# First residual of a cross-attention and mixture-of-experts block: GpSimd's two passes moved into VectorE's additions

## The chip, the cores and the metric

The kernel runs on one core of a Trainium2 chip. The engines are named as in the profile: PE is TensorE (PEld its weight loads), DVE is VectorE, ACT is ScalarE, POOL is GpSimd, SP is SyncE. Each engine works through its own queue in order, and they wait for one another on semaphores. The metric is the device time of one execution in microseconds (us).

## The reference

`x` is 4 batches of 512 rows with 512 values. For each batch an adjacency of 512 x 512 is learned from a context of 512 x 128, and added to `x` together with a share of the normalized `x`. The sum goes through a mixture of 16 experts (two for each row) with one shared expert.

```python
sim = jnp.einsum('bhnd,bhmd->bnm', Q, K) / (jnp.sqrt(jnp.float32(d)) * H)
k = max(1, int(n * TOP_K_RATIO))                       # 153 of 512
threshold = jax.lax.top_k(sim, k)[0][:, :, -1:]
A_learned = jax.nn.sigmoid(sim) * (sim >= threshold)
A_learned = (A_learned + jnp.swapaxes(A_learned, -1, -2)) * 0.5
gamma = jax.nn.sigmoid(gamma_raw)
attn = (1.0 - gamma) * layernorm(x) + gamma * A_learned
x = x + attn                                            # the first residual
x = x + ffn(layernorm(x))                               # 16 experts, top 2, and a shared one
```

With the layer norm's mean and variance of a row, the first residual is `x * (1 + a) - mean * a + A + A^T`, where `a = (1 - gamma) / sqrt(var + eps)` and `A` is the masked sigmoid times gamma / 2. All data are float32; the large products are made of three passes on parts ("hi" and "lo") of each operand.

## The kernel before

The four batches are called 0 to 3 here. Tiles hold 128 rows, so a batch has four tiles (`NT`), numbered `j`. The order of work on each engine is written out by hand; there is no planner. Behind the four batches comes the loop over the 16 experts, from about 288 us on.

The front of a batch goes like this. TensorE computes `sim` (`attention`), and VectorE searches for the threshold of each row in four rounds (`search`) and then exactly (`threshold`); ScalarE counts for half of the tiles. ScalarE writes tanh(sim / 2) into `adj` (`tanhs`), and GpSimd turns it into the sigmoid times gamma / 2 (`sigmoids`, L1297). `adjacency` on VectorE masks the four tiles of `adj` (L1023). TensorE transposes `adj` in 16 pieces (`turn_adjacency`, L402), four for each tile `i`, into the two PSUM banks t0 and t1 by turns: tile 2 needs t0 free again, tile 3 needs t1.

The first residual is put together in place in `x_sb[b]`. GpSimd's `base` has two parts: first small operations on [128, 4] (L1308 to L1312, the factor `ln_mul` = 1 + a and the addend `ln_add` from the row sums that ScalarE made), then four scalings, `x_sb = x_sb * ln_mul + ln_add` (L1314). GpSimd's `add_adjacency` adds the masked tile (L1321). VectorE's `residual` adds the transposed tile out of PSUM (L1037), which frees the bank, and takes the statistics of the sum (L1032). The moment `x_moment[..., 0, :]` is the negative mean.

Then GpSimd's `normed` makes the normalized rows `xn` from it (L1334), TensorE transposes them, ScalarE and VectorE write the parts `xT_hi` and `xT_lo` (L1145), and TensorE computes the gate and the shared expert, in two halves of 256 rows (n = 2b and 2b + 1) for each batch.

What else is in GpSimd's queue near these places:

- `shared_low`: the low parts of the shared expert's three weight matrices, 1408 and 1536 elements per partition (L1284). The first stands right behind batch 0's `add_adjacency` and waits for ScalarE's high part (L617).
- `hidden_values`: products and low parts of the shared expert's hidden values (L1360, L1353), with `sigmoids` of the next batch between them.
- `scores`: two small operations for the gate (L1343, L1344).
- `add_residual`: two additions of `x_sb` to the shared expert's result (L1372), each once ScalarE has copied its half of `y_sb` (L625). The first pair of a batch stands right behind `add_adjacency` of the next batch.
- `spread`: a square root that VectorE's next search waits for (L1290).

## Time and profile before

| | |
|---|---|
| runs | 517.38, 511.7, 510.67 us |
| median | 511.7 us |
| span of the profiled execution | 514.3 us |
| its own time, with what lies around the span | not shown on the page; of the three runs only 517.38 us can hold the span |
| TensorE busy | 407.5 us (79%), 2720 matmuls |
| VectorE busy | 338.2 us (66%), 846 instructions |
| ScalarE busy | 282.6 us (55%), 523 instructions |
| GpSimd busy | 247.0 us (48%), 250 instructions |
| chain that ended last | PE 56%; DVE 26%; ACT 5%; issue 4%; POOL 4%; DMA 3% |

The page cuts the span into 40 slices of 12.9 us and gives each engine's busy share in tenths:

```profile
PE   6024168496987979788965799999999999999990
DVE  1788589788878798886184366666666666666610
POOL 2048845718556494863339315445444444434322
```

The last 18 or so slices are the expert loop, where TensorE stands at 9 throughout. Ahead of it VectorE is the fullest engine in most slices, and TensorE has low ones: those are the places where a batch's residual is put together. The chain is followed back from the last instruction: at each step to what released it. The times of instructions in the rows below count from the start of the span, and one of several alike that follow each other are merged with their number (x4).

### The profile page before, as it was taken

How to read it: one execution, taken by the hardware profiler on the slowest of the kernel's cores; microseconds unless marked ns; L12 is line 12 of the kernel's file. 1: busy time of each engine (PE TensorE's matmuls, PEld its weight loads, DVE VectorE, ACT ScalarE, POOL GpSimd, SP SyncE). 2: the span in 40 equal slices, each digit the busy share in tenths (PEclk: the TensorE clock that was granted, in tenths of full speed). 3: DMA queues.
4: the chain of work that ended last, by engine and by line, in shares of the span. 5: the costliest groups of instructions: out<-in, count | busy, mean ns of one | idle time of the engine just before them, and what ended most of it. 6: DMA issues, size and time to landing. Idle time of an engine off the chain costs nothing.

```text
span 514.3 us, 8147 instructions
## 1 busy us (share of the span) xinstructions
PE 407.5 (79%) x2720; PEld 353.4 (69%) x2720; DVE 338.2 (66%) x846; ACT 282.6 (55%) x523; POOL 247.0 (48%) x250
## 2 busy tenths in 40 slices
PE   6024168496987979788965799999999999999990
PEld 2012147364874868677864799999999999999980
DVE  1788589788878798886184366666666666666610
ACT  4474548655268645432851366666666666666630
POOL 2048845718556494863339315445444444434322
PEclk9757569699697989798989699999999999999995
DMA  7400240010701020005107558998988888888533
GB/s 249 137 0 1 82 160 1 1 43 1 225 1 41 2 105 21 21 22 185 52 2 223 207 141 237 254 249 234 255 241 233 248 236 248 243 243 246 94 41 41
DMA packets 26702, 67.70 MB, mean 132 GB/s; under 512 B 3280, under 2 KB 3536, under 8 KB 26672
## 3 DMA queue, kind: packets, MB, share of 16 engines
q1 hardware_dynamic: 19504, 50.58, 29.6%
q0 software_dynamic: 7168, 16.78, 16.5%
q8 instruction: 12, 0.20, 0.2%
q14 instruction: 18, 0.15, 0.1%
HBM read 50.57 MB, written 16.78 MB: 131 GB/s over the span
## 4 chain that ended last, share of the span: by engine, by line
PE 56%; DVE 26%; ACT 5%; issue 4%; POOL 4%; DMA 3%; DVEq 0%; POOLq 0%; SPq 0%; ACTq 0%
PE gu_bank L418 11%; PE gu_bank L419 11%; PE gu_bank L420 11%; PE y_bank L418 5%; PE y_bank L420 4%; PE y_bank L419 4%; DVE adj L1023 4%; PE bank_t L407 4%; DVE above L851 3%; PE bank_t L402 2%; PE bank_s L467 2%; DVE below L964 1%; DMA xn<-xn_rows,slot_token 1%; DVE x_sb L1037 1%; ACT signs L633 1%
## 5 line engine op out<-in xcount | busy, mean ns | idle before, releaser
L418 PE MATMUL gu_bank<-xT_hi,w_hi 128*128 128x256 f32 (+1 forms) x576 | 162.9, 283 | 1.5 <-DVE xT_lo L1145 1.5
L419 PE MATMUL gu_bank<-xT_lo,w_hi 128*128 128x256 f32 (+1 forms) x576 | 161.3, 280 | 0.0
L420 PE MATMUL gu_bank<-xT_hi,w_lo 128*128 128x256 f32 (+1 forms) x576 | 161.1, 280 | 0.0
L1395 POOL DMA_INDIRECT out<-y_sb,slot_token x32 | 54.9, 1716 | 122.8 <-DMA out<-y_sb,slot_token 102.0
L1158 DVE TENSOR_TENSOR w_lo<-w_raw,w_hi 128x1408 fp32r<-128x1408 f32 (+1 forms) x48 | 80.4, 1677 | 43.5 <-ACT w_hi L617 43.3
L418 PEld LDWEIGHTS gu_bank<-xT_hi,w_hi 128*128 128x128 f32 (+1 forms) x576 | 105.2, 183 | 3.3 <-issue 2.4
L419 PEld LDWEIGHTS gu_bank<-xT_lo,w_hi 128*128 128x128 f32 (+1 forms) x576 | 105.2, 183 | 1.2 <-issue 0.5
L420 PEld LDWEIGHTS gu_bank<-xT_hi,w_lo 128*128 128x128 f32 (+1 forms) x576 | 105.1, 182 | 0.0
L617 ACT ACTIVATE w_hi<-w_raw 128x1408 fp32r<-128x1408 f32 (+1 forms) x51 | 71.5, 1410 | 0.2 <-issue 0.2
L594 ACT ACTIVATE silu_g<-gu_bank 128x256 f32<-128x256 f32 (+1 forms) x72 | 27.6, 383 | 70.1 <-PE gu_bank L420 69.8
L418 PE MATMUL y_bank<-w_hi,hidden_hi 128*128 128x512 f32 x144 | 59.4, 413 | 7.8 <-POOL hidden_lo L1353 7.8
L407 PE MATMUL bank_t<-ident,xn 128*128 128x128 f32 x192 | 31.3, 312 | 32.8 <-POOL xn L1334 18.2
L420 PE MATMUL y_bank<-w_hi,hidden_lo 128*128 128x512 f32 x144 | 56.6, 393 | 0.0
L419 PE MATMUL y_bank<-w_lo,hidden_hi 128*128 128x512 f32 x144 | 56.5, 393 | 0.0
L407 PEld LDWEIGHTS bank_t<-ident,xn 128*128 128x128 f32 x192 | 25.1, 160 | 37.3 <-POOL xn L1334 22.1
L1383 POOL DMA_INDIRECT xn<-xn_rows,slot_token x32 | 39.3, 1228 | 13.8 <-issue 8.2
L610 ACT ACTIVATE hidden_hi<-hidden 128x256 fp32r<-128x256 f32 (+1 forms) x72 | 29.7, 412 | 28.8 <-DVE hidden L1216 23.2
L1360 POOL TENSOR_TENSOR hidden<-silu_g,up_u 128x256 f32<-128x256 f32 (+1 forms) x24 | 19.2, 802 | 51.8 <-ACT up_u L604 51.8
L1145 DVE TENSOR_TENSOR xT_lo<-bank_t,xT_hi 128x512 fp32r<-128x512 f32 x48 | 31.1, 687 | 18.4 <-ACT xT_hi L754 9.5
L418 PEld LDWEIGHTS y_bank<-w_hi,hidden_hi 128*128 128x128 f32 x144 | 27.1, 188 | 17.0 <-POOL hidden_lo L1353 11.8
L1222 DVE TENSOR_TENSOR hidden_lo<-hidden,hidden_hi 128x256 fp32r<-128x256 f32 (+1 forms) x48 | 20.4, 425 | 27.8 <-ACT hidden_hi L610 27.8
L644 ACT ACTIVATE signs<-sim,probe 128x512 bf16<-128x512 f32 x32 | 22.8, 715 | 26.4 <-DVEq L846 15.1
(174 smaller groups left out, 715.2 us busy)
## 6 DMA issues: line engine op xcount, KB each, us to landing
w_raw<-in_W1T SPq DMA_DIRECT2D x16, 704.0 KB, 4.6
w_raw<-in_W3T SPq DMA_DIRECT2D x16, 704.0 KB, 4.7
w_raw<-in_W2T SPq DMA_DIRECT2D x16, 512.0 KB, 4.0
x_sb<-in_x SPq DMA_DIRECT2D x4, 1024.0 KB, 6.9
xn_rows<-xn SPq DMA_DIRECT2D x4, 1024.0 KB, 8.1
out<-y_sb SPq DMA_DIRECT2D x8, 512.0 KB, 3.1
w_raw<-in_W2T SPq DMA_DIRECT2D x16, 192.0 KB, 4.3
ctx_sb<-in_ctxT SPq DMA_DIRECT2D x4, 256.0 KB, 3.7
```

Of the source, the lines that this page charges most:

```text
L407: last = nc.tensor.transpose(dst[:, c * P:(c + 1) * P], src[:, c * P:(c + 1) * P], ident[:, :])
L418: nc.tensor.matmul(dst, w[0], v[0], start=first, stop=False)
L419: nc.tensor.matmul(dst, w[0], v[1], start=False, stop=False)
L420: return nc.tensor.matmul(dst, w[1], v[0], start=False, stop=last)
L594: nc.scalar.activation(silu_g[0:rows, m, :], gu_bank[m][0:rows, 0:CAP], ACT.Silu).then_inc(silu_ready, 1)
L610: nc.scalar.activation(hidden_hi[0:rows, m, :], hidden[0:rows, m, :], ACT.Copy).then_inc(h_hi_ready, 1)
L617: nc.scalar.activation(hi[:, :, :], raw[:, :, :], ACT.Copy).then_inc(ready, 1)
L644: last = nc.scalar.activation(signs[:, j % 2, :], sim[b % 2][:, j, :], ACT.Sign, scale=-1.0, bias=probe[:, 0, j:j + 1], accum_out=probe[:, ...
L1145: nc.vector.tensor_tensor(lo, which[:, :].rearrange("p (c t) -> p c t", c=DK), hi.bitcast(F32), ALU.subtract).then_inc(free, 1)
L1158: nc.vector.tensor_tensor(lo[:, :, :], raw[:, :, :], hi[:, :, :].bitcast(F32), ALU.subtract).then_inc(w_split, 1)
L1383: nc.gpsimd.indirect_dma_start(out=x_slots[r][:, a, :], out_offset=None, in_=xn_rows[:, :], in_offset=bass.IndirectOffsetOnAxis(ap=slot_to ...
L1395: nc.gpsimd.indirect_dma_start(out=out_rows[:, :], out_offset=bass.IndirectOffsetOnAxis(ap=slot_token[:, at:at + 1], axis=0), in_=y_sb[e % ...
```

## The change

- `base` on GpSimd keeps its small operations. The addend goes to a tile of its own, `base_add`, and the four scalings (L1314) are gone. Behind the small operations it sets a new semaphore, `base_ready`.
- `add_adjacency` on GpSimd is gone (L1321), all four batches.
- `adjacency` on VectorE gets, behind the four mask operations, a wait for `base_ready` and four operations `x_sb = x_sb * ln_mul + adj`, one for each tile, which set `adj_added`.
- `residual` on VectorE adds `base_add` in the same operation as the transposed tile: `x_sb = (x_sb + base_add) + adjT`.

```diff
--- before.py
+++ after.py
@@ -199,6 +199,7 @@
         ln_a = sb("ln_a", [P, NT])
         ln_mul = sb("ln_mul", [P, NT])
         ln_add = sb("ln_add", [P, NT])
+        base_add = sb("base_add", [P, NT])
         xn = sb("xn", [P, NT, D])
         xT_hi = [sb(f"xT_hi{r}", [P, DK, CAP], F32R) for r in range(2)]
         xT_lo = [sb(f"xT_lo{r}", [P, DK, CAP], F32R) for r in range(2)]
@@ -256,6 +257,7 @@
         sim_ready, tanh_ready = sem("sim_ready"), sem("tanh_ready")
         sim_stats, std_ready = sem("sim_stats"), sem("std_ready")
         sig_ready, adj_ready, adj_added = sem("sig_ready"), sem("adj_ready"), sem("adj_added")
+        base_ready = sem("base_ready")
         probe_ready, signs_ready = sem("probe_ready"), sem("signs_ready")
         x_stats = sem("x_stats")
         x1_stats, xn_ready, xn_stored = sem("x1_stats"), sem("xn_ready"), sem("xn_stored")
@@ -1022,6 +1024,12 @@
                 for j in range(NT):
                     nc.vector.scalar_tensor_tensor(out=adj[:, j, :], in0=sim[b % 2][:, j, :], scalar=thr[:, j:j + 1],
                                                    in1=adj[:, j, :], op0=ALU.is_ge, op1=ALU.mult).then_inc(adj_ready, 1)
+                dve.wait_ge(base_ready, b + 1)
+                for j in range(NT):
+
+                    dve.wait_ge(adj_ready, NT * b + j + 1)
+                    nc.vector.scalar_tensor_tensor(out=x_sb[b][:, j, :], in0=x_sb[b][:, j, :], scalar=ln_mul[:, j:j + 1],
+                                                   in1=adj[:, j, :], op0=ALU.mult, op1=ALU.add).then_inc(adj_added, 1)
 
             def residual(b):
 
@@ -1034,7 +1042,8 @@
                 for j in range(NT):
                     dve.wait_ge(adj_added, NT * b + j + 1)
                     src, free = given(("adjT", b, j))
-                    nc.vector.tensor_tensor(x_sb[b][:, j, :], x_sb[b][:, j, :], src[:, :], ALU.add).then_inc(free, 1)
+                    nc.vector.scalar_tensor_tensor(out=x_sb[b][:, j, :], in0=x_sb[b][:, j, :], scalar=base_add[:, j:j + 1],
+                                                   in1=src[:, :], op0=ALU.add, op1=ALU.add).then_inc(free, 1)
                     if j:
                         behind(j - 1)
                 aggregate(behind(NT - 1), mv_y, x1_stats)
@@ -1308,18 +1317,9 @@
                 chained(nc.gpsimd.tensor_scalar(x_var[:, :], x_moment[:, b % 2, 1, :], 1.0 / D, 0.0, ALU.mult, ALU.add))
                 rstd(x_var[:, :])
                 chained(nc.gpsimd.tensor_scalar(ln_a[:, :], ln_a[:, :], gamma_c[:, 2:3], 1.0, ALU.mult, ALU.mult))
-                nc.gpsimd.tensor_tensor(ln_add[:, :], x_moment[:, b % 2, 0, :], ln_a[:, :], ALU.mult)
+                nc.gpsimd.tensor_tensor(base_add[:, :], x_moment[:, b % 2, 0, :], ln_a[:, :], ALU.mult)
                 chained(nc.gpsimd.tensor_scalar(ln_mul[:, :], ln_a[:, :], 1.0, 1.0, ALU.mult, ALU.add))
-                for j in range(NT):
-                    last = nc.gpsimd.tensor_scalar(x_sb[b][:, j, :], x_sb[b][:, j, :], ln_mul[:, j:j + 1],
-                                                   ln_add[:, j:j + 1], ALU.mult, ALU.add)
-                chained(last)
-
-            def add_adjacency(b):
-                for j in range(NT):
-                    pool.wait_ge(adj_ready, NT * b + j + 1)
-                    nc.gpsimd.tensor_tensor(x_sb[b][:, j, :], x_sb[b][:, j, :], adj[:, j, :],
-                                            ALU.add).then_inc(adj_added, 1)
+                pool.sem_inc(base_ready, 1)
 
             def normed(b):
 
@@ -1403,7 +1403,6 @@
             spread(0)
             sigmoids(0)
             base(0)
-            add_adjacency(0)
             shared_low((0,))
             spread(1)
             shared_low((1,))
@@ -1417,8 +1416,6 @@
                 hidden_values(2 * b, b + 1 if more else None)
                 if more:
                     scores(b)
-                if more:
-                    add_adjacency(b + 1)
                 add_residual(2 * b)
                 if b + 2 < B:
                     spread(b + 2)
```

VectorE's queue at a batch's residual, before (x_sb is the running sum, bank_t the transposed tile in PSUM, bn the statistics):

```order
L1023 SCALAR_TENSOR_TENSOR adj<-sim,thr,adj 128x512 x4
L1037 TENSOR_TENSOR x_sb<-x_sb,bank_t 128x512 x2
L1032 BN_STATS bn<-x_sb 128x6
L1037 TENSOR_TENSOR x_sb<-x_sb,bank_t 128x512
L1032 BN_STATS bn<-x_sb 128x6
L1037 TENSOR_TENSOR x_sb<-x_sb,bank_t 128x512
L1032 BN_STATS bn<-x_sb 128x6 x2
```

and now:

```order
L1025 SCALAR_TENSOR_TENSOR adj<-sim,thr,adj 128x512 x4
L1031 SCALAR_TENSOR_TENSOR x_sb<-x_sb,ln_mul,adj 128x512 x4
L1045 SCALAR_TENSOR_TENSOR x_sb<-x_sb,base_add,bank_t 128x512 x2
L1040 BN_STATS bn<-x_sb 128x6
L1045 SCALAR_TENSOR_TENSOR x_sb<-x_sb,base_add,bank_t 128x512
L1040 BN_STATS bn<-x_sb 128x6
L1045 SCALAR_TENSOR_TENSOR x_sb<-x_sb,base_add,bank_t 128x512
L1040 BN_STATS bn<-x_sb 128x6 x2
```

Four operations have come in between the mask and the first addition out of PSUM, and the additions have changed their form.

GpSimd's queue from batch 0's small operations on, before (w_lo<-w_raw,w_hi is the subtraction of `shared_low`):

```order
L1312 TENSOR_SCALAR ln_mul<-ln_a 128x4
L1314 TENSOR_SCALAR x_sb<-x_sb,ln_mul,ln_add 128x512 x4
L1321 TENSOR_TENSOR x_sb<-x_sb,adj 128x512 x4
L1284 TENSOR_TENSOR w_lo<-w_raw,w_hi 128x1408
L1290 TENSOR_TENSOR std_s<-mv_s,half_power 128x4
```

and now:

```order
L1320 TENSOR_TENSOR base_add<-x_moment,ln_a 128x4
L1321 TENSOR_SCALAR ln_mul<-ln_a 128x4
L1293 TENSOR_TENSOR w_lo<-w_raw,w_hi 128x1408
L1299 TENSOR_TENSOR std_s<-mv_s,half_power 128x4
L1293 TENSOR_TENSOR w_lo<-w_raw,w_hi 128x1408
```

The first weight subtraction now stands right behind the small operations. (L1321 is another line in the changed kernel than before; where the text names a line of GpSimd without more, it is that of the kernel before.)

GpSimd's queue from the scores of batch 0 on, before:

```order
L1343 TENSOR_SCALAR score<-logit 128x64
L1344 TENSOR_TENSOR score<-score,soft 128x64
L1321 TENSOR_TENSOR x_sb<-x_sb,adj 128x512 x4
L1372 TENSOR_TENSOR y_sb<-y_sb,x_sb 128x512 x2
L1290 TENSOR_TENSOR std_s<-mv_s,half_power 128x4
```

and now:

```order
L1343 TENSOR_SCALAR score<-logit 128x64
L1344 TENSOR_TENSOR score<-score,soft 128x64
L1372 TENSOR_TENSOR y_sb<-y_sb,x_sb 128x512 x2
L1299 TENSOR_TENSOR std_s<-mv_s,half_power 128x4
```

The additions of y and x follow the scores directly.

## Rows read from the trace of the kernel before

**Rows 1.** stretches: us, busy us (instructions) by engine, granted clock, DMA share, GB/s

```profile
93.00:106.00 13.00, 6.89 (x21) 4.28 (x22) 10.87 (x18) 7.82 (x21) 8.75 (x6) 0.61 0.11 41
106.00:152.00 46.00, 39.38 (x246) 32.46 (x244) 36.54 (x143) 23.88 (x52) 25.23 (x34) 0.89 0.20 64
...
288.00:500.00 212.00, 212.00 (x1560) 199.77 (x1560) 128.38 (x171) 127.57 (x202) 85.74 (x58) 0.99 0.80 215
```

**Rows 2.** chain of waits: start us, us on it, engine, output, line

```profile
...
39.33 4.84 DVE adj L1023 x4
...
206.59 4.32 DVE adj L1023 x4
...
```

**Rows 3.** timeline, batch 1's mask: start us, us, what, count, [idle <-releaser]

```profile
93.44 1.41 DVE L1023 SCALAR_TENSOR_TENSOR adj<-sim,thr,adj 128x512 f32<-128x512 f32 x2 [1.24 <-issue]
```

**Rows 4.** timeline, GpSimd and VectorE, behind it

```profile
94.27 1.71 POOL L1321 TENSOR_TENSOR x_sb<-x_sb,adj 128x512 f32<-128x512 f32 x1 [3.12 <-DVE adj L1023]
...
94.77 1.75 DVE L1023 SCALAR_TENSOR_TENSOR adj<-sim,thr,adj 128x512 f32<-128x512 f32 x1
...
100.52 1.27 POOL L1372 TENSOR_TENSOR y_sb<-y_sb,x_sb 128x512 f32<-128x512 f32 x1
```

**Rows 5.** timeline, GpSimd and VectorE, from 53.5 us

```profile
53.53 3.15 POOL L1284 TENSOR_TENSOR w_lo<-w_raw,w_hi 128x1408 fp32r<-128x1408 f32 x1
53.59 3.10 DVE L841 SCALAR_TENSOR_TENSOR probe<-std_s,mv_s 128x4 f32<-128x4 f32 x1 [1.19 <-POOL std_s L1290]
```

**Rows 6.** timeline, batch 0's additions out of PSUM, GpSimd beside them

```profile
44.98 1.29 DVE L1037 TENSOR_TENSOR x_sb<-x_sb,bank_t 128x512 f32<-128x512 f32 x2 [0.82 <-PE bank_t L402]
...
46.49 3.17 POOL L1284 TENSOR_TENSOR w_lo<-w_raw,w_hi 128x1408 fp32r<-128x1408 f32 x1
...
46.95 0.69 DVE L1037 TENSOR_TENSOR x_sb<-x_sb,bank_t 128x512 f32<-128x512 f32 x1
```

**Rows 7.** timeline, GpSimd and VectorE, batch 1's scaling and the search beside it

```profile
67.76 3.05 POOL L1314 TENSOR_SCALAR x_sb<-x_sb,ln_mul,ln_add 128x512 f32<-128x512 f32 x4
...
67.96 0.60 DVE L855 TENSOR_SCALAR probe<-probe 128x2 f32<-128x2 f32 x1
...
70.23 0.59 DVE L884 TENSOR_TENSOR step_a<-bracket 128x4 f32<-128x4 f32 x1
...
71.85 0.69 DVE L1145 TENSOR_TENSOR xT_lo<-bank_t,xT_hi 128x512 fp32r<-128x512 f32 x1 [0.22 <-DVE probe L890]
...
74.50 0.17 DVE L855 TENSOR_SCALAR probe<-probe 128x2 f32<-128x2 f32 x1
```

**Rows 8.** timeline, ScalarE, the high part of the first shared weight

```profile
41.73 1.38 ACT L617 ACTIVATE w_hi<-w_raw 128x1408 fp32r<-128x1408 f32 x1 [0.17 <-issue]
```

**Rows 9.** timeline, ScalarE, the first of batch 2's two copies of y

```profile
155.88 0.58 ACT L625 ACTIVATE y_sb<-y_bank 128x512 f32<-128x512 f32 x1
```

**Rows 10.** timeline, VectorE, masks of batches 2 and 3 with their waits

```profile
151.98 2.63 DVE L1023 SCALAR_TENSOR_TENSOR adj<-sim,thr,adj 128x512 f32<-128x512 f32 x3 [3.47 <-POOL adj L1297]
...
206.59 1.20 DVE L1023 SCALAR_TENSOR_TENSOR adj<-sim,thr,adj 128x512 f32<-128x512 f32 x1 [2.33 <-POOL adj L1297]
```

**Rows 11.** timeline, batch 1: both copies of y, and the fourth mask operation

```profile
92.96 1.07 ACT L625 ACTIVATE y_sb<-y_bank 128x512 f32<-128x512 f32 x2
...
96.45 1.75 DVE L1023 SCALAR_TENSOR_TENSOR adj<-sim,thr,adj 128x512 f32<-128x512 f32 x1
```

**Rows 12.** timeline, VectorE, the first addition out of PSUM in batches 1 and 2

```profile
99.47 0.69 DVE L1037 TENSOR_TENSOR x_sb<-x_sb,bank_t 128x512 f32<-128x512 f32 x1 [1.28 <-PE bank_t L402]
...
157.56 0.69 DVE L1037 TENSOR_TENSOR x_sb<-x_sb,bank_t 128x512 f32<-128x512 f32 x1 [1.27 <-PE bank_t L402]
```

**Rows 13.** timeline, batch 3: the first copy of y, and the gate behind the transposes

```profile
210.49 0.58 ACT L625 ACTIVATE y_sb<-y_bank 128x512 f32<-128x512 f32 x1
...
214.53 0.56 PE L418 MATMUL gu_bank<-xT_hi,w_hi 128*128 128x256 f32 x1
...
216.36 0.28 PE L420 MATMUL gu_bank<-xT_hi,w_lo 128*128 128x256 f32 x1
```

## The prediction

> **What bounds the kernel now.** I read the stretches first. From 288 us on TensorE is busy all the time, at a granted clock of 0.99 [rows 1]: that is the expert loop, which the change doesn't touch. So whatever the change does happens ahead of about 230 us and reaches the end as a shift. In that front the chain of waits walks along VectorE in every batch: mask (L1023), transposes, additions, statistics, then the next search. The mask of each of the four batches stands on the chain with 4.3 to 4.8 us for four instructions [rows 2]. In the stretch around one, VectorE is busy 10.9 of 13 us and TensorE 6.9 [rows 1]; VectorE is what one waits for.
>
> Then I read single instructions. Two facts carry the sum.
>
> First, the price of a two-input VectorE operation on 512 elements. Two back to back take 1.41 us [rows 3], and one takes about 0.74, so each further one adds 0.67 us. The same instruction takes 1.75 us when GpSimd's addition of x and the mask (L1321) runs, and that takes 1.71 us then [rows 4], where a GpSimd addition of this size with nothing in its way has 1.27 us (L1372) [rows 4]. The two take turns, about 1.67 us a pair. The extreme case: an operation of VectorE on four elements takes 3.10 us beneath a weight subtraction of 3.15 us on GpSimd [rows 5]. So a two-input VectorE operation waits out the whole GpSimd instruction, however long. VectorE's addition of the transposed tile out of PSUM (L1037) keeps its 0.69 us within such a subtraction [rows 6]: it doesn't wait.
>
> Second, what GpSimd's first removed pass (L1314, 3.05 us for four) blocks today. Batch 1's lies at 67.76 us beside the small steps of VectorE's search. Four of those take 0.59 to 0.62 us, the first at 67.96 and the last at 70.23 us [rows 7], where such a step has 0.17 us one round later [rows 7].
>
> **The change, part by part.** VectorE gets 16 new two-input operations, four per batch, directly behind the mask, and its four additions out of PSUM become a form with a scalar per partition. GpSimd loses 16 scalings and 16 additions. The rest of its queue keeps its order, so what stood behind them can start earlier, and that is where the trouble lies.
>
> *Batch 0.* GpSimd's additions no longer beset the mask. It starts at 39.33 us [rows 2] and needs four steps of 0.67 us, to 42.01; the four new operations would last to 44.69. But GpSimd, now free, goes on to the first weight subtraction as soon as ScalarE's high part is there. ScalarE starts that at 41.73 us and takes 1.38 us [rows 8], and GpSimd needs some 0.08 us to see a semaphore (the first mask operation ends near 94.19 us, GpSimd starts at 94.27 [rows 3, 4]): 43.2 us. The second new operation holds until 43.35; then GpSimd has its 3.1 us, the third waits until about 46.5, and the fourth is through at 47.8. Today the addition of the transposed tile starts at 44.98 us [rows 6]. The spacing behind it stays, since the second pair of transposes waits for the first additions in both kernels. Cost: 47.85 - 44.98 = **+2.9 us**. Behind the additions on VectorE stand the statistics of batch 1; for these GpSimd's root, and with it ScalarE's counting, waits, so all of it shifts.
>
> *The scaling at 67.76 us.* VectorE comes to the second pair of xT_lo (L1145, 71.85 us) straight from the search; its releaser is VectorE's own step [rows 7], and TensorE waits for that pair. Four steps lose 0.60 - 0.16 us each: **-1.8 us**. The scalings of batches 2 and 3 lie ahead of a wait: VectorE is idle for 3.47 and 2.33 us before those masks, until GpSimd has the sigmoids [rows 10]. They give nothing.
>
> *Batch 1.* GpSimd now goes from the scores straight to adding y and x (L1372), once ScalarE has copied y: two copies take 1.07 us from 92.96 us [rows 11], one 0.58 [rows 9]. It arrives at 93.6 us, within the first mask operation, and its two additions block the second and third, just as L1321 does now. The mask is complete at 98.2 us, as today [rows 11]. The new operations then run free, to 100.8 us, where the addition starts at 99.47 today, held until then by the transposes [rows 12]. **+1.35 us**.
>
> *Batch 2.* The first three mask operations take what they take now, 2.63 us from 151.98 [rows 10]. The fourth begins at 154.54 and is free this time. New operations are due at 155.21, 155.88, 156.55 and 157.22 us. GpSimd's two additions of y arrive at 155.88 + 0.58 + 0.08 = 156.54 us [rows 9]: a dead heat with the third. If GpSimd wins, two of the four wait, 1.0 us each, and the addition starts at 159.9 us; if VectorE wins, one waits, 158.95. Today it is 157.56 [rows 12]. That is +2.4 or +1.4 us; I take the middle, **+1.9 us**. The Trainium skill (SBUF — State Buffer, section Who interferes with whom) states that the order of issue decides which of the two is blocked, and not the shape of the operation. By that rule the sum would be 0.5 us more or less here, and it gives no third value.
>
> *Batch 3* has the same spacing: the mask at 206.59, y at 210.49 us [rows 2, 13], 3.90 us apart as in batch 2. Here the path goes by TensorE: its second pair of transposes waits until the first additions have freed the banks, and the shared expert's gate follows at 214.53 us [rows 13]. The first pair can begin 1.1 us earlier, which frees nothing. **+1.9 us** again, with the same two ends.
>
> *The new addition out of PSUM.* The trace doesn't have this form. Its nearest rows are L1037, 0.69 us with one input in PSUM [rows 6], and L1023, 0.74 us with both in SBUF and a scalar [rows 3]. I take L1037's, as it shares the PSUM input: 0 us. At most it is 0.05 us x 16 = 0.8 us; nothing makes it cheaper.
>
> **Sum:** 2.9 - 1.8 + 1.35 + 1.9 + 1.9 = +6.25 us. The profiled execution's span is 514.3 us; what lies around it isn't shown, and of the three times only 517.38 us can hold it, 3.1 us more. The median, 511.7 us, is 2.6 us below that span, so I put the difference on the median: **518.0 us**, 1.2% more. What a measurement of this kernel can tell from no change is about 2%, 10.2 us.
>
> **The rivals.** *Nothing collides, and the change gains.* All eight two-input operations of a batch run free. The addition starts in batch 0 at 44.75 instead of 44.98 us (-0.2), in batch 1 at 98.85 instead of 99.47 (-0.6), in batches 2 and 3 at 157.9 instead of 157.56 (+0.35 each), and the search keeps its 1.8 us: -1.9 us, 509.8 us. For it: what besets the mask today does go. Against it: the subtraction's input is there at 43.1 us, and [rows 5] shows what it then does. The Trainium skill (GPSIMD Engine Reference, section 3.1) has an addition on GpSimd at 1.96 times VectorE's time; by it, moving the work is a gain. Here it is 1.27 to 0.74 us [rows 3, 4], but GpSimd's time lies beside the transposes and VectorE's on the path. 12%.
>
> *TensorE's clock makes it slower by over 2%.* Between the two pairs of transposes TensorE will wait 2 to 3.5 us where it hardly waits now. Already the stretch of batch 1's mask has a mean grant of 0.61, the next 0.89 [rows 1], and the gate behind batch 3's transposes begins at the lower level (1.2 GHz): eight matmuls take the 1.83 us from 214.53 to 216.36 [rows 13], 0.23 us each, where the expert loop has 212 us for 1560, 0.14 us each [rows 1]. A gate and up has 72 of them. If the lower level lasts on, each costs 0.09 us more. From 45 such matmuls over the batches on, the loss is over 4 us more and the whole over 10.2 us; with all 72 of batches 2 and 3 it is +13, 531 us, with half of them 525 us. For it: the new waits. Against it: TensorE already waits before those transposes, and comes back within eight. 12%.
>
> The rest, 76%, is my forecast's mechanism within its bounds: both heats won, 2.9 - 1.8 + 1.35 + 1.4 + 1.4 = +5.25 us; both lost and the dearer form, 2.9 - 1.8 + 1.35 + 2.4 + 2.4 + 0.8 = +8.05 us; and 1.8 us lower if the collision in batch 0 is only half as long.
>
> **How the numbers follow.** The forecast's own range is +3.5 to +8.5 us, 515 to 520 us. For eight in ten I reach into the near parts of both rivals: 512.5 to 522.5 us. Faster by over 2% would need -10.2 us, for which the trace has no place: 2%. Slower by over 2% is the clock and what adds to it: 13%. Within 2%: 85%.
>
> **What would show it.** In the new profile: batch 0's third new operation at 3.5 us or more, beneath the subtraction that starts at 43.4 us; the first addition out of PSUM near 47.8 us; the four search steps back at 0.17 us; batch 1's mask still 4.8 us long and its new operations at 0.74; in batches 2 and 3 one or two new operations at 1.75 us, and the additions 1.4 to 2.4 us later behind the mask's start than now. It is wrong if the new operations are free in batch 0, if GpSimd's additions of y come elsewhere, or if far more than eight matmuls of a gate are slow. The expert loop has to keep its length.

## The result: 2.9% slower, outside the predicted range

| | before | changed |
|---|---|---|
| runs, us | 517.38, 511.7, 510.67, 511.24 | 528.05, 528.35, 528.73, 527.12 |
| median, us | 511.5 | 528.2 |
| ratio, 95% interval | | 1.029 [1.023, 1.035] |
| span of the profiled execution, us | 514.3 | 526.3 |
| TensorE's mean granted clock | 0.889 | 0.887 |

The forecast was 518.0 us, within 512.5 to 522.5 us. The change costs about 16.7 us by the medians, where the sum said 6.25. The two profiled executions are only 12.0 us apart, as that of the kernel before was its slowest (517.38 us). The page of the changed kernel begins with busy time, share and instructions of each engine:

```profile
PE 419.1 (80%) x2720; PEld 361.4 (69%) x2720; DVE 345.4 (66%) x862; ACT 282.5 (54%) x523; POOL 219.9 (42%) x218
...
PE   6114178396977978788976799999999999999990
...
DVE  0798689878879797974284366666666666666610
...
POOL 2032825218352564353329315454544544444222
```

GpSimd lost its 32 instructions and 27 us of work, VectorE has 16 more and 7 us. But TensorE, with the same 2720 matmuls, is busy 419.1 instead of 407.5 us. That is the first sign that VectorE's front is not all.

The second is the expert loop. Its stretch of 212 us, behind its start as in [rows 1] (columns as there):

```profile
295.00:507.00 212.00, 212.00 (x1531) 199.85 (x1531) 126.99 (x169) 126.48 (x198) 90.96 (x58) 0.99 0.82 214
```

TensorE does 1531 matmuls there instead of 1560 [rows 1], at the same granted clock of 0.99. The same is seen in the two copies of y that end each expert on ScalarE. These are the first and the last pair of all sixteen, first of the kernel before, then of the changed one (timeline: start, us, what):

```profile
302.33 1.30 ACT L788 ACTIVATE y_sb<-y_bank,table 128x512 f32<-128x512 f32 x2 [1.18 <-PE y_bank L420]
...
499.77 1.31 ACT L788 ACTIVATE y_sb<-y_bank,table 128x512 f32<-128x512 f32 x2 [2.23 <-DMA out<-y_sb,slot_token]
```

```profile
309.52 1.30 ACT L790 ACTIVATE y_sb<-y_bank,table 128x512 f32<-128x512 f32 x2 [1.33 <-PE y_bank L422]
...
511.99 1.32 ACT L790 ACTIVATE y_sb<-y_bank,table 128x512 f32<-128x512 f32 x2 [2.27 <-PE y_bank L422]
```

Fifteen experts take 197.44 us before, 13.16 each, and 202.47 us now, 13.50 each: **+5.0 us in a part where no instruction was changed**. The first pair comes 7.2 us later. Together that is 12.2 us; what lies behind the last pair is 0.2 us shorter, which gives the 12.0 us between the spans.

Now the front. Batch 0 on VectorE and GpSimd:

```profile
41.23 2.74 DVE L1025 SCALAR_TENSOR_TENSOR adj<-sim,thr,adj 128x512 f32<-128x512 f32 x4 [1.56 <-issue]
43.89 2.73 DVE L1031 SCALAR_TENSOR_TENSOR x_sb<-x_sb,ln_mul,adj 128x512 f32<-128x512 f32 x4
46.54 1.40 DVE L1045 SCALAR_TENSOR_TENSOR x_sb<-x_sb,base_add,bank_t 128x512 f32<-128x512 f32 x2
```

```profile
45.91 3.76 POOL L1293 TENSOR_TENSOR w_lo<-w_raw,w_hi 128x1408 fp32r<-128x1408 f32 x1 [7.53 <-ACT w_hi L619]
```

and ScalarE's high part, which the subtraction waits for:

```profile
44.45 4.02 ACT L619 ACTIVATE w_hi<-w_raw 128x1408 fp32r<-128x1408 f32 x3 [0.17 <-issue]
```

All four new operations are free: four in 2.73 us. GpSimd's weight subtraction comes within the fourth, waits for it, and then lies beside the additions out of PSUM, which don't wait. Batches 1 and 2 on VectorE and GpSimd:

```profile
93.74 4.76 DVE L1025 SCALAR_TENSOR_TENSOR adj<-sim,thr,adj 128x512 f32<-128x512 f32 x4 [1.23 <-issue]
98.43 2.73 DVE L1031 SCALAR_TENSOR_TENSOR x_sb<-x_sb,ln_mul,adj 128x512 f32<-128x512 f32 x4
101.08 1.39 DVE L1045 SCALAR_TENSOR_TENSOR x_sb<-x_sb,base_add,bank_t 128x512 f32<-128x512 f32 x2
...
152.63 3.30 DVE L1025 SCALAR_TENSOR_TENSOR adj<-sim,thr,adj 128x512 f32<-128x512 f32 x4 [2.65 <-POOL adj L1306]
155.85 3.74 DVE L1031 SCALAR_TENSOR_TENSOR x_sb<-x_sb,ln_mul,adj 128x512 f32<-128x512 f32 x4
159.52 1.39 DVE L1045 SCALAR_TENSOR_TENSOR x_sb<-x_sb,base_add,bank_t 128x512 f32<-128x512 f32 x2
```

```profile
93.94 3.35 POOL L1372 TENSOR_TENSOR y_sb<-y_sb,x_sb 128x512 f32<-128x512 f32 x2 [2.47 <-ACT y_sb L627]
...
157.19 3.54 POOL L1372 TENSOR_TENSOR y_sb<-y_sb,x_sb 128x512 f32<-128x512 f32 x2 [2.47 <-ACT y_sb L627]
```

In batch 1 GpSimd's additions of y and x hold the mask at 4.76 us. In batch 2 they hold one new operation (four in 3.74 instead of 2.73 us). Batch 3 looks the same (VectorE, then GpSimd's sigmoids and what follows them):

```profile
210.56 2.81 DVE L1025 SCALAR_TENSOR_TENSOR adj<-sim,thr,adj 128x512 f32<-128x512 f32 x4 [3.50 <-POOL adj L1306]
213.29 3.73 DVE L1031 SCALAR_TENSOR_TENSOR x_sb<-x_sb,ln_mul,adj 128x512 f32<-128x512 f32 x4
216.95 1.39 DVE L1045 SCALAR_TENSOR_TENSOR x_sb<-x_sb,base_add,bank_t 128x512 f32<-128x512 f32 x2
```

```profile
207.71 1.99 POOL L1306 TENSOR_SCALAR adj<-adj,gamma_c 128x2048 f32<-128x2048 f32 x1
209.67 0.71 POOL L1353 TENSOR_TENSOR hidden_lo<-hidden,hidden_hi 96x256 fp32r<-96x256 f32 x1
```

The mask starts 0.86 us behind the end of the sigmoids (209.70). Behind that batch's residual TensorE goes on to gate and up of the shared expert; these are the first matmul and the 19th and 20th, and the stretch up to the 19th with its granted clock (columns as in [rows 1]):

```profile
219.36 0.56 PE L420 MATMUL gu_bank<-xT_hi,w_hi 128*128 128x256 f32 x1
...
223.34 0.37 PE L420 MATMUL gu_bank<-xT_hi,w_hi 128*128 128x256 f32 x1
223.55 0.28 PE L421 MATMUL gu_bank<-xT_lo,w_hi 128*128 128x256 f32 x1
```

```profile
219.36:223.34 3.98, 3.98 (x20) 3.98 (x19) 3.75 (x11) 0.00 (x0) 0.00 (x0) 0.50 0.28 104
```

So 19 matmuls run at the lower level (a grant of 0.50), 0.21 us each, where the kernel before has eight [rows 13]. The search's blocked steps, last, where [rows 7] has 0.59 us for the same step_a:

```profile
70.42 0.16 DVE L886 TENSOR_TENSOR step_a<-bracket 128x4 f32<-128x4 f32 x1
...
71.61 1.29 DVE L1154 TENSOR_TENSOR xT_lo<-bank_t,xT_hi 128x512 fp32r<-128x512 f32 x2 [0.22 <-DVE probe L892]
```

Two theories for two halves: the loop is slower because `base_add` moved the tiles behind it, and the front is slower by VectorE's added work and by what it collides with.

### The profile page after: what moved, and what is told of

It is laid out like the page before. It is cut to its first block, busy times and chain, and to the rows that moved or that the text cites. A ratio compares the mean times of both kernels' runs of the same rounds, so it can differ in the third digit from the quotient of the medians.

```text
span 526.3 us, 8138 instructions
## 1 busy us (share of the span) xinstructions
PE 419.1 (80%) x2720; PEld 361.4 (69%) x2720; DVE 345.4 (66%) x862; ACT 282.5 (54%) x523; POOL 219.9 (42%) x218
## 4 chain that ended last, share of the span: by engine, by line
PE 62%; DVE 20%; ACT 5%; issue 4%; POOL 4%; DMA 3%; DVEq 0%; POOLq 0%; SPq 0%; ACTq 0%
PE gu_bank L422 12%; PE gu_bank L420 12%; PE gu_bank L421 12%; PE y_bank L420 4%; PE y_bank L422 4%; PE y_bank L421 4%; PE bank_t L409 4%; PE bank_t L395 3%; PE bank_s L469 2%; DVE adj L1025 2%; DVE x_sb L1031 2%; DVE below L966 1%; DVE x_sb L1045 1%; DVE above L853 1%; DMA xn<-xn_rows,slot_token 1%
## 5 line engine op out<-in xcount | busy, mean ns | idle before, releaser
L420 PE MATMUL gu_bank<-xT_hi,w_hi 128*128 128x256 f32 (+1 forms) x576 | 165.4, 287 | 1.5 <-DVE xT_lo L1154 1.5
L422 PE MATMUL gu_bank<-xT_hi,w_lo 128*128 128x256 f32 (+1 forms) x576 | 164.5, 286 | 0.0
L421 PE MATMUL gu_bank<-xT_lo,w_hi 128*128 128x256 f32 (+1 forms) x576 | 163.8, 284 | 0.0
L420 PEld LDWEIGHTS gu_bank<-xT_hi,w_hi 128*128 128x128 f32 (+1 forms) x576 | 106.5, 185 | 3.3 <-issue 2.4
L1383 POOL DMA_INDIRECT xn<-xn_rows,slot_token x32 | 45.6, 1425 | 13.4 <-issue 8.8
L395 PE MATMUL bank_t<-k_sb,q_sb 128*128 128x512 f32 x32 | 19.7, 765 | 23.7 <-ACT k_sb L573 23.7
```

The source lines that it names most:

```text
L395: nc.tensor.matmul(dst[:, :], q_sb[:, j * P:(j + 1) * P], k_sb[:, :], start=True, stop=True).then_inc(done, 1)
L420: nc.tensor.matmul(dst, w[0], v[0], start=first, stop=False)
L421: nc.tensor.matmul(dst, w[0], v[1], start=False, stop=False)
L422: return nc.tensor.matmul(dst, w[1], v[0], start=False, stop=last)
L1383: nc.gpsimd.indirect_dma_start(out=x_slots[r][:, a, :], out_offset=None, in_=xn_rows[:, :], in_offset=bass.IndirectOffsetOnAxis(ap=slot_to ...
```

## Experiments: the expert loop

All ratios are to the kernel before on the same chip, with the 95% interval. On these chips the kernel before itself ran from 508 to 528 us, so a ratio says more than a time.

**tile_only.** `base_add` (16 bytes per partition, which take 32) stands ahead of xn, xT_hi, xT_lo, hidden_hi, hidden_lo and y_sb. In the kernel before:

```diff
+        base_add = sb("base_add", [P, NT])
         xn = sb("xn", [P, NT, D])
```

> The kernel before with nothing new but the tile base_add, which no instruction uses. It moves everything allocated behind it (xn, xT_hi, xT_lo, hidden_hi, hidden_lo, y_sb) by 32 bytes per partition, from starts at multiples of 64 bytes to starts 32 bytes past one. Theory A (TensorE reads operands that start 32 bytes off a multiple of 64 more slowly): the gate and up matmuls of the expert loop come every 118 ns instead of 113.7 ns, an expert takes 13.56 instead of 13.2 us, and the whole is 6 to 8 us longer than before, 517.5 to 519.5 us. Theory B (the loop is slower for what the engines do or for where the program's instructions lie): no change, 511 to 512 us and 113.7 ns. Theory C (chance of one execution or one chip): 511 to 512 us as well, and the change itself would not show 118 ns again.

Measured: 520.9 us, ratio 1.015 [1.004, 1.026]. First and last expert:

```profile
302.59 1.31 ACT L789 ACTIVATE y_sb<-y_bank,table 128x512 f32<-128x512 f32 x2 [1.32 <-PE y_bank L421]
...
505.05 1.32 ACT L789 ACTIVATE y_sb<-y_bank,table 128x512 f32<-128x512 f32 x2 [2.27 <-PE y_bank L421]
```

13.50 us per expert: an unused tile has the whole loss of the loop. The start of the first pair, 302.59 against 302.33 us, says little, as it differs by more between executions (see below).

**tile_last.** The changed kernel, the tile behind everything else:

```diff
-        base_add = sb("base_add", [P, NT])
         xn = sb("xn", [P, NT, D])
...
         y_sb = [sb(f"y_sb{r}", [P, HALVES, D]) for r in range(2)]
+        base_add = sb("base_add", [P, NT])
```

> The changed kernel with base_add allocated last, behind y_sb, so that every other tile starts where it does in the kernel before. The instructions are the same. Theory A: the expert loop comes back to 13.2 us per expert and 113.7 ns per gate matmul; what is left is the front, and the time is 519 to 522 us (528.2 less 5.7 of the loop, less up to 2.5 in the shared expert). Theory B: 528 us, 118 ns. Theory C: the loop comes back here as well, but then the kernel with the tile alone is at 511 us.

Measured: 520.8 us, ratio 1.017 [1.008, 1.027].

```profile
306.88 1.30 ACT L790 ACTIVATE y_sb<-y_bank,table 128x512 f32<-128x512 f32 x2 [1.21 <-PE y_bank L422]
...
504.30 1.32 ACT L790 ACTIVATE y_sb<-y_bank,table 128x512 f32<-128x512 f32 x2 [2.23 <-DMA out<-y_sb,slot_token]
```

13.16 us per expert, as before. Theories B and C fall. The front's share stays: about 9 us (0.0173 x 514.85), within 4 and 14.

**xT_shifted** and **hidden_shifted.** 32 bytes ahead of the tiles of one kind in the kernel before, and 32 behind them. The tiles between the pads move by 32 bytes, and all that lies behind the second pad by 64:

```diff
+        pad_a = sb("pad_a", [P, NT])
         xT_hi = [sb(f"xT_hi{r}", [P, DK, CAP], F32R) for r in range(2)]
         xT_lo = [sb(f"xT_lo{r}", [P, DK, CAP], F32R) for r in range(2)]
+        pad_b = sb("pad_b", [P, NT])
```

> The kernel before with xT_hi and xT_lo alone 32 bytes further on (a pad before them and one behind them); xn, hidden_hi and hidden_lo start at multiples of 64 bytes as before. Theory A in the form that the moving operand counts: the gate and up matmuls take 118 ns, those of y stay at 235.2 ns, and nearly all of the loss of the tile alone is here, +5 to +7 us. In the form that the weight load counts (hidden is the stationary operand of y): no change here.

> The kernel before with hidden_hi and hidden_lo alone 32 bytes further on (they are loaded as weights for y). If the weight load counts: y's matmuls at 237.9 ns instead of 235.2 ns, 36 of them per expert and half, +1.5 to +2 us. If only the moving operand counts: no change, 511 to 512 us, and the 2.7 ns of y came from something else, such as xn or y_sb.

Measured: xT 1.019 [1.009, 1.029], hidden 1.002 [0.997, 1.008]. With xT moved:

```profile
300.61 1.30 ACT L790 ACTIVATE y_sb<-y_bank,table 128x512 f32<-128x512 f32 x2 [1.28 <-PE y_bank L422]
...
502.50 1.32 ACT L790 ACTIVATE y_sb<-y_bank,table 128x512 f32<-128x512 f32 x2 [2.22 <-PE y_bank L422]
```

13.46 us per expert; with hidden moved 13.19 us. It is xT, the moving operand of the gate and up matmuls; of the tiles that moved, these matmuls read no other. In the loop they come 4.2 ns later each, 0.30 us for the 72 of an expert.

**pad64.** To show that it is the start within 64 bytes, 64 unused bytes in the place of the 32:

```diff
+        pad_a = sb("pad_a", [P, 16])
         xn = sb("xn", [P, NT, D])
```

> The kernel before with an unused tile of 64 bytes per partition where base_add stood, so that xn, xT_hi, xT_lo and all behind them move on by 64 bytes and start at multiples of 64 again. Theory A (the start within 64 bytes counts): no change, 113.7 ns per gate matmul, ratio 0.995 to 1.005. Rival, any move of these tiles costs (what lies beside what, not the start): 118 ns and a ratio of 1.015, as with the 32 bytes.

Measured: 1.009 [1.005, 1.012], and

```profile
298.07 1.30 ACT L789 ACTIVATE y_sb<-y_bank,table 128x512 f32<-128x512 f32 x2 [1.30 <-PE y_bank L421]
...
501.78 1.32 ACT L789 ACTIVATE y_sb<-y_bank,table 128x512 f32<-128x512 f32 x2 [2.22 <-DMA out<-y_sb,slot_token]
```

13.58 us per expert. **My theory A fell in its form**: a start at a multiple of 64 is no protection. What the kernel before has is xT 64 bytes past a multiple of 128, and the weights, which TensorE loads meanwhile, at a multiple of 128. Two theories were left, D (the distance of 64 bytes between the two) and E (the place of xT). **all64** tells them apart by moving the weights too:

```diff
+        pad_a = sb("pad_a", [P, 16])
         raw_base = nc.sbuf_base
         w1_raw = sb("w1_raw", [P, DK, I])
```

> The kernel before with 64 unused bytes per partition ahead of the raw weights, so that the weights, xT, hidden and the rest behind them all move by 64 bytes: xT now starts at a multiple of 128, the weights 64 bytes past one. Theory D (distance: the moving operand and the weights loaded beside it must lie 64 bytes apart within 128): 113.7 ns per gate matmul, ratio 0.995 to 1.005. Theory E (place: xT itself must start 64 bytes past a multiple of 128): 118 ns, ratio 1.008 to 1.015.

Measured: 0.994 [0.988, 1.001].

```profile
301.99 1.30 ACT L789 ACTIVATE y_sb<-y_bank,table 128x512 f32<-128x512 f32 x2 [1.20 <-PE y_bank L421]
...
499.18 1.31 ACT L789 ACTIVATE y_sb<-y_bank,table 128x512 f32<-128x512 f32 x2 [2.23 <-DMA out<-y_sb,slot_token]
```

13.15 us per expert, with xT at a multiple of 128 as in pad64. E falls, D stands. **xT64**, **xT96** (the pads of xT_shifted with 16 and 16, or 24 and 8 elements, so that all behind them moves by 128 bytes) and **tile128** complete it; tile128 is the changed kernel with

```diff
         base_add = sb("base_add", [P, NT])
+        pad_a = sb("pad_a", [P, 24])
```

> The kernel before with xT_hi and xT_lo alone 64 bytes further on, at a multiple of 128 as the weights are. Both theories D and E: 118 ns per gate matmul, an expert 13.5 us. If it stays at 113.7 ns, the loss with the 64-byte tile came from xn, hidden or y_sb.

> The kernel before with xT_hi and xT_lo alone 96 bytes further on, 32 bytes past a multiple of 128. Both theories D and E: about 118 ns per gate matmul, as at 96 bytes past one. A theory in which only an overlap with the weights' own 64-byte half counts: halfway, 115 to 117 ns.

> The changed kernel with 96 unused bytes behind base_add, so that everything behind it moves by 128 bytes and keeps its place within 128. Theories D and E: 113.7 ns per gate matmul and 235.3 ns per matmul of y, ratio to the kernel before 1.014 to 1.020, as with the tile last. If moving by any amount costs: 118 ns, ratio 1.029.

| start within 128 bytes: xT / weights | kernel | us per expert |
|---|---|---|
| 64 / 0 | before, tile_last, hidden_shifted, tile128 | 13.16, 13.16, 13.19, 13.23 |
| 0 / 64 | all64 | 13.15 |
| 96 / 0 | tile_only, xT_shifted | 13.50, 13.46 |
| 0 / 0 | pad64, xT64 | 13.58, 13.55 |
| 32 / 0 | xT96 | 13.48 |

One execution each for xT64 (521.7 us) and xT96 (525.3 us); tile128 is at 1.020 [1.013, 1.027]. The loop was as D expected in all three; the matmuls of y in tile128 were not (238.2 ns instead of 235.2), which is most of its 0.07 us more per expert. The half-way value for xT96 did not come. xT64 and tile128 move what lies behind xT by the same 128 bytes and differ in where xT and xn stand: that leaves no other tile of the loop for the difference between them.

## Experiments: the front

**y_behind**, on tile_last. GpSimd's additions of y wait until VectorE's new operations are through:

```diff
+                if more:
+                    pool.wait_ge(adj_added, NT * (b + 2))
                 add_residual(2 * b)
```

> The changed kernel with base_add allocated last, and GpSimd's two additions of y (L1372) held until the four new operations of VectorE are through, so that they lie beside the additions out of PSUM, which wait for nobody. If these collisions are what the front lost: in batch 1 the mask is 2.7 us long instead of 4.8 and the first addition out of PSUM starts 5.4 us behind the mask's start instead of 7.3; in batches 2 and 3 it starts 5.4 to 5.8 us behind the end of the sigmoids instead of 6.9 and 7.3. Sum -2.0 - 1.3 - 1.5, so 4 to 5 us less than with the tile last alone, a ratio to the kernel before of 1.007 to 1.010. Rival, the new work of VectorE itself is the cost: the ratio stays at 1.017. Second rival, the held additions delay GpSimd's next work (the root that the next search waits for): over 1.017.

Measured: 1.006 [1.003, 1.010], 1.1% below tile_last. Batch 1:

```profile
91.56 2.74 DVE L1025 SCALAR_TENSOR_TENSOR adj<-sim,thr,adj 128x512 f32<-128x512 f32 x4 [1.24 <-issue]
94.22 2.73 DVE L1031 SCALAR_TENSOR_TENSOR x_sb<-x_sb,ln_mul,adj 128x512 f32<-128x512 f32 x4
96.87 1.40 DVE L1045 SCALAR_TENSOR_TENSOR x_sb<-x_sb,base_add,bank_t 128x512 f32<-128x512 f32 x2
```

Mask and new operations are free, the addition comes 5.31 us behind the mask's start instead of 7.34. The two ratios are 5.7 us apart, where I expected 4 to 5 for these collisions; their intervals together leave anything from 0.5 to 10.9 us.

**no_new_ops**, on tile_last: the sixteen new operations are left out, so x is not scaled and does not get the masked tile.

```diff
                     dve.wait_ge(adj_ready, NT * b + j + 1)
-                    nc.vector.scalar_tensor_tensor(out=x_sb[b][:, j, :], ...).then_inc(adj_added, 1)
+                    dve.sem_inc(adj_added, 1)
```

> The same kernel with the tile last, with the sixteen new operations left out (x is neither scaled nor does it get the masked tile; the rest runs as it does). If each microsecond of VectorE there is on the path: the additions out of PSUM start when the transposes are there, about 2 us behind the end of the mask. Sixteen operations are 10.7 us and what collides with them 2 to 3 us, less the waits for the transposes that they hide today (about 1.3 us a batch): -6 to -8 us against the tile last alone, ratio 1.002 to 1.005. Rival, the transposes bound it anyway: -1 to -3 us, ratio 1.012 to 1.015.

Measured: 0.995 [0.991, 0.999], 11.5 us below tile_last by the ratios, where I expected 6 to 8; the intervals leave 6 to 17. The profiled executions tell the steps. Batch 2 of tile_last, then of no_new_ops:

```profile
149.90 3.28 DVE L1025 SCALAR_TENSOR_TENSOR adj<-sim,thr,adj 128x512 f32<-128x512 f32 x4 [2.58 <-POOL adj L1306]
153.11 3.74 DVE L1031 SCALAR_TENSOR_TENSOR x_sb<-x_sb,ln_mul,adj 128x512 f32<-128x512 f32 x4
156.76 1.39 DVE L1045 SCALAR_TENSOR_TENSOR x_sb<-x_sb,base_add,bank_t 128x512 f32<-128x512 f32 x2
```

```profile
148.99 3.29 DVE L1025 SCALAR_TENSOR_TENSOR adj<-sim,thr,adj 128x512 f32<-128x512 f32 x4 [4.42 <-POOL adj L1305]
153.57 1.59 DVE L1044 SCALAR_TENSOR_TENSOR x_sb<-x_sb,base_add,bank_t 128x512 f32<-128x512 f32 x2 [1.28 <-PE bank_t L404]
```

From the mask's start to the first addition there are 6.86 us with the new operations and 4.58 without; over the four batches the step gets shorter by 1.74, 1.29, 2.28 and 1.83 us. That is 7.1 us of the 10.7 that sixteen operations of 0.67 us take: without them VectorE waits for the transposes. The first pair of y comes 7.3 us earlier, at 299.60 instead of 306.88 us. Against the kernel before, a first residual with no such work at all would save just 2.6 us.

**split_pairs** (new operations of tiles 2 and 3 behind the first two additions out of PSUM) and **split_behind** (with y_behind's wait as well), on tile_last:

```diff
-                for j in range(NT):
+                added(b, (0, 1))
...
                 for j in range(NT):
+                    if j == 2:
+                        added(b, (2, 3))
                     dve.wait_ge(adj_added, NT * b + j + 1)
...
```

> The changed kernel with the tile last, and the new operations of tiles 2 and 3 moved behind the first two additions out of PSUM, into the time in which VectorE waits for TensorE's second pair of transposes. GpSimd's additions of y stay where they are. If VectorE's idle time there (about 0.5 us) and the banks, which come free 1.3 us earlier, are what counts: the last addition ends 0.7 to 1.3 us earlier in each batch, -3 to -5 us, ratio to the kernel before 1.007 to 1.011. Rival, GpSimd's additions of y now meet other VectorE operations and take the gain: no change, 1.017. Second rival, VectorE's total work counts, not its order: no change either, but without waits on it.

> Both edits together: the tile last, tiles 2 and 3 behind the first two additions, and GpSimd's additions of y held until all four new operations are through. If both act on their own: mask 2.7 us in batches 0 and 1, last addition out of PSUM 7.8 to 8.2 us behind the mask's start instead of 9.5 in the kernel before and 11.4 in the changed one, -7 to -9 us against the tile last alone: ratio to the kernel before 0.998 to 1.004. If the search's gain of 1.8 us also reaches the end it may be at 0.995. Rival: the front is bound elsewhere and the ratio stays at 1.010 or over.

Measured: 1.015 [1.008, 1.021] and 1.015 [1.010, 1.019]. Both miss, the first by its middle only: its interval reaches into what I had expected. Batch 0 of split_pairs, VectorE and GpSimd:

```profile
45.01 3.48 DVE L1033 SCALAR_TENSOR_TENSOR x_sb<-x_sb,ln_mul,adj 128x512 f32<-128x512 f32 x2
```

```profile
44.09 3.18 POOL L1297 TENSOR_TENSOR w_lo<-w_raw,w_hi 128x1408 fp32r<-128x1408 f32 x1 [7.84 <-ACT w_hi L619]
```

Moved behind, the third new operation falls under the weight subtraction: the collision that the prediction had in batch 0. In batch 3 the normalized rows came 5 us earlier behind the mask than in tile_last (19.8 to 25.1 us), but the gate then stood 11.8 instead of 9.2 us behind them. The rest of the miss was not followed.

**warm_y_behind** and **warm_before**: 24 transposes that nobody reads, ahead of the mask's, on y_behind and on the kernel before:

```diff
+                dst, done = take(("adjT", b, 0))
+                for k in range(24):
+                    nc.tensor.transpose(dst[:, 0:P], ident[:, :], ident[:, :])
                 pe.wait_ge(adj_ready, NT * (b + 1))
...
```

> The changed kernel with the tile last and the additions of y held, and with 24 transposes of the identity on TensorE ahead of each batch's transposes of the mask, into the bank that those fill next; nobody reads them. They keep TensorE at work while it would wait for the mask. If what is left over the kernel before (ratio 1.006, where the sum of the VectorE steps gives -2 us) is TensorE's lower level behind the waits: the first eight transposes of the mask take 1.1 instead of 2.0 us, the next sims and gates stand at the upper level more often, and the ratio is 0.998 to 1.002. Rival, the waits behind the first pair put the clock down again: ratio as before, 1.006. Second rival, the added transposes delay the real ones where the mask is early: over 1.006.

> The kernel before with the same 24 added transposes. If TensorE's lower level at the mask is on the path there as well: the first eight transposes in batches 1 to 3 take 1.1 instead of 2.0 us, the additions out of PSUM start 0.45 us earlier in three batches, ratio 0.996 to 0.998. Rival: the gain is specific to the longer waits of the change, and here it stays at 1.000.

Measured: 1.004 [1.001, 1.007] and 0.997 [0.993, 1.000]. TensorE in batch 2 of warm_before, then of the kernel before:

```profile
154.87 1.04 PE L406 MATMUL bank_t<-ident,adj 128*128 128x128 f32 x8
156.32 1.25 PE L406 MATMUL bank_t<-ident,adj 128*128 128x128 f32 x8 [0.41 <-DVE x_sb L1041]
```

```profile
156.34 3.93 PE L402 MATMUL bank_t<-ident,adj 128*128 128x128 f32 x16 [1.99 <-DVE adj L1023]
```

Sixteen transposes take 3.93 us at the lower level and two times eight take 1.04 and 1.25 at the upper one. The granted clock is 0.50 while the sixteen run together, and 1.00 in each of the two stretches of warm_before. So the lower level (1.2 GHz) is there, and the kernel before gains about 1.8 us, within 0.3 and 3.4, when the added transposes raise it. On the changed kernel the gain can't be told from none, and in batch 0 the added transposes delayed the rest: the first addition came 8.2 us behind the mask instead of 5.3.

**scale_late**: the kernel before, batch 1's four scalings (L1314) behind the scores of batch 0.

```diff
                 chained(nc.gpsimd.tensor_scalar(ln_mul[:, :], ln_a[:, :], 1.0, 1.0, ALU.mult, ALU.add))
+                if b != 1:
+                    scaled(b)
...
+                if b == 0:
+                    scaled(1)
                 if more:
                     add_adjacency(b + 1)
```

> The kernel before with one edit: batch 1's four scalings on GpSimd (at 67.76 us, L1314) stand behind the scores of batch 0, where GpSimd waits 3.1 us for the mask. It takes the search's gain of the change alone. If the four blocked steps of VectorE's search were on the path: batch 1's sigmoids and mask start 1.8 us earlier, ratio 0.996 to 0.998. Rival, the gain is given back (TensorE comes earlier and falls to its lower level, or the mask waits for the sigmoids): ratio 0.999 to 1.003. Second rival, the scalings block VectorE's threshold where they now lie: 1.002 to 1.006.

Measured: 0.998 [0.994, 1.002]. In the expected place, and not told from no change.

**warm24_late** and **warm14_late**: both edits on the kernel before, with 24 or 14 transposes.

> The kernel before with both small edits: 24 added transposes ahead of the mask's, and batch 1's four scalings behind the scores. If the two amounts add (0.9965 and 0.998 alone): ratio 0.993 to 0.996, 3 us less than before. If both go by the same wait: 0.996 to 0.998, as the transposes alone.

> The same with 14 added transposes instead of 24. With 24 the real transposes began 0.5 us behind the end of the mask, since the added ones were not through; with 14 they begin at once. If TensorE still comes out of them at its upper level: 0.5 us less in three batches, ratio 0.990 to 0.994. Rival: with fewer of them TensorE is back at its lower level when the mask is there, and the ratio is 0.996 to 0.999.

Measured: 0.995 [0.991, 1.000] and 0.997 [0.993, 1.001]. They don't tell whether the amounts add. The lowest versions are 0.3 to 0.6% below the kernel before, none of them clearly apart from the others. all64, which only moves tiles, is among them with 0.994, so a difference of this size can't be laid to one edit.

## Why the prediction was wrong, step by step

**The step that failed is the one that puts the expert loop at nothing: "that is the expert loop, which the change doesn't touch", and at its end "The expert loop has to keep its length."** The argument was that no instruction of the loop is touched. It overlooked the one line of the diff that moves it, the tile. The loop lost 5.0 us over fifteen experts, with no instruction and no granted clock different. The front has 576 matmuls of the same kind (eight times 72); at 4.2 ns each they are up to 2.4 us more, by estimate. Without the tile's share (tile_last) the ratio is 1.017 [1.008, 1.027], where the forecast had 1.012: within the interval. That doesn't make the front's part right in its steps:

- *Batch 0, +2.9 us:* failed. It is -0.34 us (46.54 - 41.23 = 5.31, before 44.98 - 39.33 = 5.65). The mechanism is there (split_pairs), the moment was not: the subtraction was expected 3.9 us behind the mask's start, within the second new operation, and came at 4.7, within the fourth. ScalarE began the high part 3.22 us behind the mask's start (44.45 - 41.23), where the sum took 2.40 from one execution (41.73 - 39.33). Ahead of it TensorE took 6.31 us for eight matmuls of `sim` instead of 5.51. That is not the change's doing: xT_shifted, with the front of the kernel before, has 6.65 us there and the high part at 3.54 us. The bound "half as long" did not reach this far either.
- *The search, -1.8 us:* right for the search itself. step_a takes 0.16 us, and xT_lo comes 30.4 us behind batch 0's mask instead of 32.5; 0.34 of the 2.1 us is batch 0's. How much of it reaches the next mask is open: that came 47.20 us behind batch 0's first addition here, and 48.46 or 45.63 us in executions with the front of the kernel before (the profile before, hidden_shifted), both with the blocked steps.
- *Batch 1, +1.35 us:* right against the profile before, mask 4.76 us and addition at 7.34 instead of 6.03, +1.31. Part of that is luck: in hidden_shifted, xT_shifted and pad64, which leave this place alone, the mask takes 4.30 us and the addition comes at 5.1, against which it would be +2.2.
- *Batch 2, +1.9 between +1.4 and +2.4:* VectorE won the third operation, +1.31 (6.89 instead of 5.58). I took the middle of a dead heat; the lower end held. GpSimd's addition, started at 157.19, waited for the third new operation and then held the fourth. The Trainium skill (SBUF — State Buffer, section Who interferes with whom) has this lock taken in order of issue, and the trace agrees.
- *Batch 3, +1.9:* the addition is 0.81 us later behind the mask's start (6.39, before 5.58), and the mask itself starts 0.86 us behind the sigmoids, where it started 0.04 us behind them before (sigmoids to 206.55, mask at 206.59). +1.6, but half of it for a reason that I did not have. The delay is there in tile_last and both split kernels, not in y_behind. VectorE isn't held by the sigmoids then: ahead of the mask it reads a value and branches on it (L1016), and the mask begins 3.14 us behind the end of that read, 3.11 us in tile_last, tile128 and both split kernels, where it is 0.98 and 0.88 us in batches 0 and 1. Why the branch takes longer there no run shows.
- *The new form, 0 within 0.8 us:* two of them take 1.40 instead of 1.29 us [rows 6], one 0.73 instead of 0.69. The upper bound, 0.05 us each, was the value.

These terms sum to -0.34 - 1.8 + 1.31 + 1.31 + 1.6 = +2.1 us, while tile_last says 4 to 14. So that the front's total came near the forecast is luck: an error in batch 0, and something that is missing from the sum. y_behind shows the same gap: its terms sum to -2.3 us (-0.34 - 1.8 - 0.72 + 0.28 + 0.27), it measures +3.2 [1.3, 5.1]. Three things bear on it, and they don't settle it to the microsecond.

First, TensorE's clock. The gate and up behind batch 3 take 10.07 us from the first start to the 72nd in tile_last, 8.99 in the kernel before: 19 matmuls at the lower level instead of eight, **+1.1 us**. It is the second rival's mechanism, and a sign that the prediction names, "far more than eight matmuls of a gate are slow", in one batch. In the changed kernel TensorE idles 2.35 us ahead of that batch's second pair of transposes, where the kernel before runs all sixteen in one piece. In y_behind this term is gone (8.91 us), but there the routing gate of batch 2 runs at the lower level: 24 matmuls start from 187.67 to 191.86 us, which in the kernel before took 2.8 us. The rival at its price, from 45 slow matmuls on, did not come. warm_y_behind, with 1.004 against 1.006, doesn't settle what such pieces are worth together.

Second, the start. Batch 0's mask begins at 41.23 instead of 39.33 us, ahead of anything that the change touches. Both places appear with both fronts (39.12 in y_behind, 41.59 in xT_shifted), so this is chance of an execution.

Third, the execution that the terms are counted from. hidden_shifted has the front of the kernel before, and its gate and up matmuls at the same 113.6 to 113.8 ns. Its first pair of y:

```profile
297.38 1.30 ACT L790 ACTIVATE y_sb<-y_bank,table 128x512 f32<-128x512 f32 x2 [1.24 <-PE y_bank L422]
```

That is 5.0 us ahead of the profile before (302.33 us), which was of the slowest run, 517.38 us against a median of 511.5, and 3.5 us ahead of y_behind (300.91). The eight profiled executions that have the front of the kernel before, whatever moved behind it, have this pair from 297.38 to 306.95 us. So terms read from one pair of executions are not good to 5 us, and I set them against ratios of many. **About 5 us of the front are not explained** by named steps, and a difference of that size lies within what the unchanged front does by itself.

*Nothing collides, and the change gains* is not refuted as an idea: y_behind is the nearest to that kernel, and it is still 0.6% slower than before.

## What to carry to other kernels

A line that allocates a tile is part of the change: work out which tiles it moves, and against which others, before calling untouched code unchanged. Allocate new small tiles last, or pad them so that what lies behind keeps its place within 128 bytes. A pass moved from a half-idle engine to the one that the chain walks along costs most of its time (7.1 of 10.7 us here, as the rest hides a wait), and the freed engine's next work arrives just where it was: hold it until it lies beside something that doesn't wait for it. And read a race between two engines from more than one execution: here one of them decided batch 0.

## What the runs showed of the hardware that I had not expected

TensorE's gate and up matmuls came every 113.5 to 114.0 ns on average, start to start in the expert loop, where xT and the weights start 64 bytes apart within 128, and every 117.4 to 118.4 ns at distances of 0, 32 and 96 (32 and 96 being the same distance in opposite directions), all at a granted clock of 1.0. The Trainium skill (SBUF — State Buffer, section Who interferes with whom) has separate, independent read ports for the moving operand and the weight load, and only VectorE's and GpSimd's shared pair in contention. Here the measurement decides: the addresses of the two operands against one another are worth 3 to 4% of these matmuls. That the two reads meet is the reading that fits; it was not seen itself. For the matmuls of y the same distance did not sort the kernels: they took 235.2 ns before, 237.5 with hidden 32 bytes on, 235.0 to 235.5 with 64 and 238.0 to 238.4 with 128, which stays open.
